# A vision tower with a two-of-eight mixture of experts on one core: Haar product halved and placed behind the first embedding tile, first expert product on both row halves of the array

## Chip, cores, metric

One Trainium2 chip, one core. The time is device microseconds of one execution. Before the change the median of 3 runs is 194.29 us (192.36 to 196.11).

## What is computed

The input is 16 images of 3 x 96 x 96 in float32. The reference, cut to what matters:

```
loc  = dwconv(gelu(conv16x16(x)))                 # patches: 6 x 6 x 16 images = 576 pixels, 192 channels
g    = gelu(conv1x1(wavelet_packet(x, 4 levels))) # Haar packet of each 16 x 16 patch: 256 bands x 3 colours
glob = conv1x1(gelu(dwconv(g)))
h    = (1 - gate) * loc + gate * glob
h    = relu(dwconv(h)); h = relu(dwconv(h)); h = dwconv(loc + h)
h    = layernorm(h) with a class token;  h = layernorm(h + attention(h))
top2 = two largest of softmax(h @ gate_w)         # 8 experts, weights renormalised
y_e  = gelu(h @ w1[e] + b1[e]) @ w2[e] + b2[e]    # 192 -> 768 -> 192
out  = layernorm(h + sum over top2 of weight * y_e + spectral term)
```

## The kernel before

The code is written per engine, with semaphores between the engines. Channels lie on partitions in the first half: 192 channels are 128 + 64, and the 64 left of `loc` and of `glob` share one tile, so an embedding has three tiles (m = 0, 1, 2) of 128 channels. Pixels are cut in two halves g = 0, 1 of 288. All matrices are float32, and each float32 matmul stands in the trace as two records of a weight load (PEld) and two of a matmul (PE).

**Start.** SyncE issues the loads `had_s` (Haar matrix), `embed` (local patch weights), four of `x_s` (two pixel halves, each in two halves of the contraction), `pw_s`, `layout_s`, `route_s`; ScalarE issues `w1t_s` (the global branch's 1x1 weights), `vecs`, `id_s` and nine small ones. TensorE runs warming products on zeros (L965: 4 of 128 x 256; L968: 12 of 64 rows x 128, alternately on the lower rows LO into bank 0 and the upper rows HI into bank 1). Then 8 products (L974) multiply the Haar matrix by `w1t_s`, which turns the wavelet packet and its 1x1 convolution into one matrix of pixels by channels; ScalarE copies it into `embed` beside the patch weights (`had_cp`, L525 and L527). `embed_half(g)` (L978 to L988) runs tiles m = 0, 1, 2 of six products each; tile 0 needs only the patch weights, tiles 1 and 2 of the first half need the copies. ScalarE takes each tile out with a gelu (L546) and scales it for the middle tap (L553); VectorE then adds the other eight taps of the depthwise convolution (L746), in the order (0,0), (0,1), (0,2) with (1,0), (1,1) with (1,2), where a pair is (g, m). TensorE's pointwise products follow.

**Between.** Three fusion convolutions, the layer norms, the attention as an affine map, and the routing to slots: every token goes to two slots, the slots are sorted by expert into S = 16 tiles of 128. GpSimd sends the token rows to their slots in memory by 10 indirect transfers (L483); the first NEAR = 2 tiles are instead picked by one-hot products (`pick_rows`, L1146), the others are turned by two transposes (`turn_rows`, L1167, L1168).

**Experts.** For each tile i: `take_rows` (ScalarE, L663) copies the turned rows out of PSUM to `xs` (128 x 256, the second 128 being 64 channels, a row of ones for the bias, zeros); `stage_w1` (VectorE, L881) copies the chosen expert's weights to `w1_cur` (128 x 1536); `first_product` (L1170 to L1180) runs 6 blocks of 128 hidden units with 2 contraction steps each, 12 matmuls of 128 x 128 x 128; `first_gelu` (ScalarE, L669) takes all 768 columns in one instruction; `second_product` (L1190) runs 6 products of 192 columns on `w2`; VectorE copies the result (L932) and GpSimd sends it to its place in memory (L491). On TensorE the order in the loop is first_product(i+1), turn_rows(i+2), second_product(i). At the end every token's two results are loaded and summed (L1223, L1224), normalised and stored. GpSimd also runs the spectral recurrence (L344 to L392) between its row sends and its result sends.

**Loads of the experts.** SyncE waits for `w1_zero` (GpSimd's memset of the padding rows, L420), then issues three loads per expert (L315, L316 and that of `w2`), one for the bias and the clearing of the slots.

## Time and profile before

| | |
|---|---|
| median of 3 runs | 194.29 us |
| profiled execution | 191.65 us |
| its span, first to last instruction | 189.8 us |
| TensorE matmul busy | 167.6 us (88%), 1072 records |
| ScalarE busy | 61.8 us (33%) |
| VectorE busy | 94.5 us (50%) |
| GpSimd busy | 102.5 us (54%) |
| mean granted TensorE clock | 0.972 |

A busy share of 88% says that TensorE rarely lacks a record; it doesn't say that a record less shortens the span. For that one reads the chain that ended last, and then the stage.

### The profile page before, as it was taken

Reading aid. Unit: us, or ns where it says so; the run is one execution under the profiler, and the core shown is the slowest. Engines: PE = TensorE matmul, PEld = TensorE weight load, DVE = VectorE, ACT = ScalarE, POOL = GpSimd, SP = SyncE. Lnnn points to the kernel's source line nnn. Section 1 sums busy time; section 2 is a strip of 40 time slices with the busy share of each in tenths; the row PEclk is TensorE's granted clock in tenths of the full one; section 3 lists DMA queues with packets and bytes.
Section 4 is the critical chain, followed back from the end, with each engine's and each line's share of the span. In section 5 each row is a group of like instructions: output and inputs, shape, how many; then the busy total and the mean of one; then the engine's idle time right before and its main releaser. Section 6 shows DMA issues by size and latency. Waiting matters only on the chain.

```text
span 189.8 us, 3187 instructions
## 1 busy us (share of the span) xinstructions
PE 167.6 (88%) x1072; PEld 145.5 (77%) x1072; DVE 94.5 (50%) x277; ACT 61.8 (33%) x147; POOL 102.5 (54%) x219
## 2 busy tenths in 40 slices
PE   7999998999996798129969899999999998999980
PEld 5777774568664586129969799999999988999960
DVE  1108899899878783685942032442222205201045
ACT  0453728675344455830021222222222022221000
POOL 1499957760004313108885778887897865322212
PEclk9999999999999999955999999999999999999999
DMA  5997059999999300002214900000001211000343
GB/s 178 338 398 280 0 165 313 312 300 281 292 288 380 112 0 5 0 2 83 83 69 113 303 1 3 0 2 3 0 0 45 82 65 41 24 22 24 87 146 96
DMA packets 13635, 23.44 MB, mean 123 GB/s; under 512 B 1788, under 2 KB 10001, under 8 KB 13491
## 3 DMA queue, kind: packets, MB, share of 16 engines
q1 hardware_dynamic: 10862, 18.68, 31.5%
q0 software_dynamic: 1248, 2.76, 4.0%
q10 hardware_dynamic: 1508, 1.80, 2.8%
q8 instruction: 9, 0.15, 0.4%
q14 instruction: 8, 0.06, 0.1%
HBM read 17.92 MB, written 5.31 MB: 122 GB/s over the span
## 4 chain that ended last, share of the span: by engine, by line
PE 78%; DVE 12%; DMA 3%; ACT 2%; issue 2%; POOL 2%; DVEq 0%; ACTq 0%; POOLq 0%
PE ps L1177 23%; PE ps L1190 17%; PE ps L1051 7%; DVE conv L746 6%; PE ps L986 6%; PE ps L1146 4%; PE ps L1112 2%; PE ps L974 2%; PE ps L965 2%; PE ps L994 2%; PE ps L1113 2%; DMA diag_s<-slot_results 2%; PE ps L995 1%; DMA slot_results<-arena,home 1%; POOL glob L467 1%
## 5 line engine op out<-in xcount | busy, mean ns | idle before, releaser
L1177 PE MATMUL ps<-conv 128*128 128x128 f32 x384 | 45.8, 276 | 2.5 <-ACT conv L663 2.5
L1177 PEld LDWEIGHTS ps<-conv 128*128 128x128 f32 x384 | 44.6, 192 | 3.3 <-ACT conv L663 3.1
L746 DVE SCALAR_TENSOR_TENSOR conv<-conv,vecs 128x240 f32<-128x240 f32 (+1 forms) x94 | 36.9, 455 | 7.3 <-ACT conv L553 6.8
L1190 PE MATMUL ps<-w_s,conv 128*128 x192 | 33.9, 327 | 1.2 <-issue 1.2
L932 DVE COPY arena<-ps 128x192 f32<-128x192 f32 x16 | 5.7, 358 | 53.5 <-PE ps L1190 44.8
L1190 PEld LDWEIGHTS ps<-w_s,conv 128*128 128x128 f32 x192 | 30.9, 190 | 1.6 <-issue 1.6
L663 ACT COPY conv<-ps 128x256 f32<-128x256 f32 x16 | 6.0, 372 | 66.6 <-PE ps L1168 43.6
L491 POOL DMA_INDIRECT slot_results<-arena,home x16 | 17.7, 1108 | 16.8 <-DVE arena L932 13.9
L986 PE MATMUL ps<-arena 128*128 128x288 f32 x72 | 17.7, 407 | 0.0
L483 POOL DMA_INDIRECT slot_rows<-sent,slots x10 | 11.9, 1193 | 10.4 <-DVE slots L856 7.6
L881 DVE COPY conv<-w_s 128x1536 f32 x16 | 15.7, 980 | 2.0 <-issue 2.0
L986 PEld LDWEIGHTS ps<-arena 128*128 128x128 f32 x72 | 13.6, 190 | 3.9 <-DMA arena<-in_x 0.3
L669 ACT ACTIVATE conv<-ps 128x768 f32<-128x768 f32 x16 | 13.0, 816 | 5.9 <-PE ps L1177 5.9
L467 POOL TENSOR_TENSOR glob<-conv 128x288 f32<-128x288 f32 (+1 forms) x4 | 3.8, 964 | 19.2 <-ACT conv L558 19.1
L412 POOL TENSOR_SCALAR diag_s<-id_s,vecs 128x128 f32<-128x128 f32 x18 | 10.5, 597 | 5.8 <-DMA id_s<-in_ident 5.8
L344 POOL TENSOR_TENSOR sw<-tr 64x2 f32<-64x2 f32 x37 | 9.1, 246 | 4.3 <-DMA slot_rows<-sent,slots 1.5
L348 POOL TENSOR_TENSOR tr<-sw 64x2 f32<-64x2 f32 x37 | 8.5, 231 | 2.9
L1146 PE MATMUL ps<-arena,sent 128*128 128x128 f32 x40 | 7.0, 351 | 3.5 <-DVE arena L862 3.5
L558 ACT ACTIVATE conv<-ps,vecs 128x288 f32<-128x288 f32 (+1 forms) x12 | 5.9, 498 | 10.9 <-PE ps L995 10.3
L1146 PEld LDWEIGHTS ps<-arena,sent 128*128 128x128 f32 x40 | 6.7, 262 | 3.6 <-issue 3.6
L746 DVE SCALAR_TENSOR_TENSOR conv<-glob,vecs,conv 128x240 f32<-128x240 f32 (+3 forms) x20 | 7.6, 439 | 1.9 <-POOL glob L467 1.8
L345 POOL TENSOR_TENSOR sw<-ar,tr 64x2 f32<-64x2 f32 x37 | 7.8, 212 | 0.0
(230 smaller groups left out, 251.3 us busy)
## 6 DMA issues: line engine op xcount, KB each, us to landing
w_s<-in_w SPq DMA_DIRECT2D x8, 576.0 KB, 13.3
w_s<-in_w SPq DMA_DIRECT2D x8, 384.0 KB
slot_rows<-zero SPq DMA_DIRECT2D x1, 2048.0 KB, 21.4
arena<-in_x SPq DMA_DIRECT2D x4, 432.0 KB, 9.5
w_s<-in_w SPq DMA_DIRECT2D x8, 192.0 KB
pw_s<-in_pw SPq DMA_DIRECT2D x1, 1152.0 KB, 11.3
arena<-slot_rows SPq DMA_DIRECT2D x1, 1024.0 KB, 7.4
route_s<-in_route SPq DMA_DIRECT2D x1, 579.5 KB, 11.2
```

The costliest lines, as they stand in the source:

```text
L344: nc.gpsimd.tensor_tensor(sw[:, 0, :], tr[:, i, :], tr[:, i + 1, :], ALU.add).then_inc(p_done, 1)
L412: nc.gpsimd.tensor_scalar(diag[:, f, t, m, :], id_s[:], vecs[:, tap:tap + 1], None, ALU.mult).then_inc(diag_rdy, 1)
L483: nc.gpsimd.indirect_dma_start(out=xd, out_offset=bass.IndirectOffsetOnAxis(ap=slots[0:w, c, t:t + 1], axis=0), in_=sent[0:w, c, t, :], in ...
L491: nc.gpsimd.indirect_dma_start(out=yd, out_offset=bass.IndirectOffsetOnAxis(ap=home[:, i:i + 1], axis=0), in_=xg[:, i, 0:D], in_offset=Non ...
L669: nc.scalar.activation(hT[:, i % 2, :], p1_ps[i % 2], ACT.Gelu_apprx_tanh).then_inc(hT_rdy, 1)
L746: ins = nc.vector.scalar_tensor_tensor(out=o, in0=a, scalar=w, in1=o, op0=ALU.mult, op1=ALU.add)
L881: nc.vector.tensor_copy(w1_cur[:, i % 2, :], w1_flat[:, bass.ds(expert * (2 * F), 2 * F)]).then_inc(w1_cur_rdy, 1)
L986: last = mm(ps[:, 4 * g + m, 0:HPX], embed[:, k, m * P:(m + 1) * P], x_s[:, k, g * HPX:(g + 1) * HPX], start=(k == 0), stop=(k == KT - 1))
L1051: last = mm(o[:, 1:G, x0 * HB:x1 * HB], mats[rows_, m, 0:rows_.stop], v[:, 0:G - 1, (x0 + dx) * HB:(x1 + dx) * HB], start=(m == 0), stop=( ...
L1146: last = mm(xg_ps[:, c * P:(c + 1) * P], ht[:, t, c * P:(c + 1) * P], oh[:, i, t, :], start=(t == 0), stop=(t == NT - 1))
L1177: last = mm(p1_ps[i % 2][:, c * P:(c + 1) * P], w1_cur[:, i % 2, k * F + c * P:k * F + (c + 1) * P], xs[:, i % 2, k * P:(k + 1) * P], star ...
L1190: last = mm(y_ps[i % 2], hT[:, i % 2, k * P:(k + 1) * P], w2_flat[:, bass.ds(expert * (FK * D) + k * D, D)], start=(k == 0), stop=(k == FK ...
```

## The change

Start: `had_s` shrinks to one 128 x 128 matrix (the Haar matrix's columns differ between its two halves only by sign), VectorE forms the sum and the difference of two arrangements of `w1t_s` (`pairs`), and 4 products replace 8. The order of loads changes, the small loads move from ScalarE to SyncE behind `route_s`, the warming row halves go from 12 to 6, tile (0,0) runs ahead of the Haar products, three products on zeros stand between them, and ScalarE's copies come after its work on tile (0,0). ScalarE also runs a one-element Gelu early.

Experts: the contraction of 192 is cut into three blocks of 64 in place of 128 + 64. Each tile of the array's rows (64 lower, 64 upper) works on its own block of 128 hidden units, in its own bank. `xs` gets a third part with the blocks swapped between the halves; the weights come packed from the host as 128 x 1152, and the bias in 6 more columns that the gelu adds.

```diff
 x loads: SyncE issues plw, x(0), then w1t_s and had_s, then x(1), pw, layout, route, and then what ScalarE issued:
+                if g == 0:
+                    sp.dma_start(w1t_s[:], w1t).then_inc(d_had, 16)
+                    sp.dma_start(had_s[:], had).then_inc(d_had, 16)
-            sp.wait_ge(w1_zero, 1)
             for e in range(E):
-                sp.dma_start(w1_s[:, e, 0, :], w1[e, 0:P, :]).then_inc(d_w1, 16)
-                sp.dma_start(w1_s[LO, e, 1, :], w1[e, P:D, :]).then_inc(d_w1, 16)
+                sp.dma_start(w1_s[:, e, :], w1[:, e, :]).then_inc(d_w1, 16)
                 sp.dma_start(w2_s[:, e, :, :], w2[e]).then_inc(d_w2, 16)
-            nc.gpsimd.memset(w1_s[HI, :, 1, :], 0.0).then_inc(w1_zero, 1)
 ScalarE:
+            act.wait_ge(zeroed, 1)
+            nc.scalar.activation(warm[:], zero[:, 0:1], ACT.Gelu)
                     middle_tap(g, t, A, V["dw1"])
+                    if (g, t) == (0, 0):
+                        haar_out()
...
-                nc.scalar.copy(xs[:, i % 2, :], xg_ps).then_inc(xs_rdy, 1)
+                nc.scalar.copy(xs[:, i % 2, 0:2 * P], xg_ps).then_inc(xs_rdy, 1)
+                nc.scalar.copy(xs[LO, i % 2, 2 * P:], xg_ps[HI, P:]).then_inc(xs_rdy, 1)
+                nc.scalar.copy(xs[HI, i % 2, 2 * P:], xg_ps[LO, 0:P]).then_inc(xs_rdy, 1)
...
-                nc.scalar.activation(hT[:, i % 2, :], p1_ps[i % 2], ACT.Gelu_apprx_tanh).then_inc(hT_rdy, 1)
+                for c in range(FK):
+                    nc.scalar.activation(hT[:, i % 2, c * P:(c + 1) * P],
+                                         p1_ps[i % 2][c % 2][:, c // 2 * P:(c // 2 + 1) * P], ACT.Gelu_apprx_tanh,
+                                         bias=w1_cur[:, i % 2, W1C - FK + c:W1C - FK + c + 1]).then_inc(hT_rdy, 1)
 VectorE (W1C = 1158):
+            dve.wait_ge(d_had, 32)
+            for pt, op in enumerate((ALU.add, ALU.subtract)):
+                nc.vector.tensor_tensor(pairs[:, pt, :], w1t_s[:, 0, :], w1t_s[:, 1, :], op).then_inc(paired, 1)
...
                 if i >= 2:
-                    dve.wait_ge(p1_mm, i - 1)
+                    dve.wait_ge(hT_rdy, FK * (i - 1))
                 nc.vector.tensor_copy(w1_cur[:, i % 2, :],
-                                      w1_flat[:, bass.ds(expert * (2 * F), 2 * F)]).then_inc(w1_cur_rdy, 1)
+                                      w1_flat[:, bass.ds(expert * W1C, W1C)]).then_inc(w1_cur_rdy, 1)
 TensorE:
-            for k in range(6):
+            for k in range(3):
                 for b, r in enumerate((LO, HI)):
                     mm(ps[:, b, 0:P], zero[r, 0:P], zero[r, 0:P], start=True, stop=True)
...
+            def haar():
+                for pt in range(2):
+                    b = 4 + 2 * pt
+                    pe.wait_ge(paired, pt + 1)
+                    mm(ps[:, b, 0:2 * D], had_s[:], pairs[:, pt, 0:2 * D], start=True, stop=True)
+                    mm(ps[:, b + 1, 0:D], had_s[:], pairs[:, pt, 2 * D:], start=True, stop=True).then_inc(had_mm, 1)
...
-            embed_half(0)
-            embed_half(1)
+            embed_tile(0, 0)
+            for k in range(3):
+                mm(ps[:, 4, 0:XW], zero[:, 0:P], zero[:], start=True, stop=True)
+            haar()
+            embed_tile(0, 1)
+            embed_tile(0, 2)
+            for m in range(3):
+                embed_tile(1, m)
...
-                for c in range(FK):
-                    for k in range(2):
-                        last = mm(p1_ps[i % 2][:, c * P:(c + 1) * P],
-                                  w1_cur[:, i % 2, k * F + c * P:k * F + (c + 1) * P],
-                                  xs[:, i % 2, k * P:(k + 1) * P], start=(k == 0), stop=(k == 1))
+                for c in range(FK // 2):
+                    for k in range(3):
+                        for h, r in enumerate((LO, HI)):
+                            last = mm(p1_ps[i % 2][h][:, c * P:(c + 1) * P],
+                                      w1_cur[r, i % 2, (3 * c + k) * P:(3 * c + k + 1) * P],
+                                      xs[r, i % 2, k * P:(k + 1) * P], start=(k == 0), stop=(k == 2))
```

## Rows read from the trace of the kernel before

**Rows 1.** The page: shares of the chain that ended last, by line.

```profile
PE ps L1177 23%; PE ps L1190 17%; PE ps L1051 7%; DVE conv L746 6%; PE ps L986 6%; PE ps L1146 4%; PE ps L1112 2%; PE ps L974 2%; PE ps L965 2%; PE ps L994 2%; PE ps L1113 2%; DMA diag_s<-slot_results 2%; PE ps L995 1%; DMA slot_results<-arena,home 1%; POOL glob L467 1%
```

**Rows 2.** Timeline, one expert tile (start us, us, instruction, idle before).

```profile
123.24 2.84 PE L1177 MATMUL ps<-conv 128*128 128x128 f32 x24
126.14 2.12 PE L1190 MATMUL ps<-w_s,conv 128*128 x12
128.09 0.27 PE L1177 MATMUL ps<-conv 128*128 128x128 f32 x1
126.34 0.37 ACT L663 COPY conv<-ps 128x256 f32<-128x256 f32 x1 [3.76 <-PE ps L1168]
126.61 0.82 ACT L669 ACTIVATE conv<-ps 128x768 f32<-128x768 f32 x1
```

**Rows 3.** Timeline, TensorE, warming products on row halves and what follows.

```profile
5.36 1.17 PE L968 MATMUL ps<-zero 64*128 64x128 f32 x18
6.37 0.28 PE L968 MATMUL ps<-zero 64*128 64x128 f32 x2
6.57 0.59 PE L974 MATMUL ps<-w1t_s,had_s 128*128 128x384 f32 x1
7.00 0.49 PE L974 MATMUL ps<-w1t_s,had_s 128*128 128x384 f32 x1
```

**Rows 4.** Timeline, TensorE, single records where the array's tile changes.

```profile
47.94 0.33 PE L1051 MATMUL ps<-conv,diag_s 128*128 128x200 f32 x1
48.20 0.41 PE L1051 MATMUL ps<-conv,diag_s 64*64 64x240 f32 x1
```

**Rows 5.** Timeline, ScalarE, instructions one behind the other.

```profile
77.42 2.87 ACT L651 ACTIVATE sent<-zc,root 128x192 f32<-128x192 f32 x8 [0.34 <-POOL root L475]
47.04 0.78 ACT L563 ACTIVATE conv<-ps,vecs 64x144 f32<-64x144 f32 x2
42.16 0.37 ACT L608 COPY xf<-ps 128x256 f32<-128x256 f32 x1
42.42 0.36 ACT L609 COPY xf<-ps 64x256 f32<-64x256 f32 x1
```

**Rows 6.** Timeline, the second expert tile's rows and its product.

```profile
95.28 0.61 PE L1146 MATMUL ps<-arena,sent 128*128 128x128 f32 x4
97.01 0.37 ACT L663 COPY conv<-ps 128x256 f32<-128x256 f32 x1 [6.41 <-PE ps L1146]
97.44 0.38 PE L1177 MATMUL ps<-conv 128*128 128x128 f32 x1 [1.55 <-ACT conv L663]
```

**Rows 7.** Timeline, end of the experts; last row of the page's groups.

```profile
171.33 4.07 PE L1190 MATMUL ps<-w_s,conv 128*128 x24
171.53 0.81 ACT L669 ACTIVATE conv<-ps 128x768 f32<-128x768 f32 x1 [3.54 <-PE ps L1177]
142.64 1.55 POOL L491 DMA_INDIRECT slot_results<-arena,home  x1 [0.18 <-issue]
...
L491 POOL DMA_INDIRECT slot_results<-arena,home x16 | 17.7, 1108 | 16.8 <-DVE arena L932 13.9
```

**Rows 8.** Stretches: us, busy of PE, PEld, DVE, ACT, POOL, clock, DMA share, GB/s.

```profile
0.00:2.80 2.80, 1.62 (x4) 1.35 (x5) 0.77 (x5) 0.00 (x0) 0.85 (x10) 1.00 0.30 48
75.50:78.10 2.60, 0.00 (x0) 0.00 (x0) 1.36 (x8) 2.13 (x8) 0.85 (x1) 1.00 0.00 0
80.30:85.50 5.20, 1.62 (x7) 1.56 (x7) 4.33 (x22) 1.72 (x3) 0.48 (x1) 0.50 0.01 2
```

**Rows 9.** Timeline, TensorE and VectorE, the embedding; an addition of two tiles.

```profile
10.55 17.74 PE L986 MATMUL ps<-arena 128*128 128x288 f32 x72
12.02 0.51 PE L986 MATMUL ps<-arena 128*128 128x288 f32 x1
93.97 0.34 DVE L903 TENSOR_TENSOR ow<-ow,bkr 73x192 f32<-73x192 f32 x1
23.61 11.91 DVE L746 SCALAR_TENSOR_TENSOR conv<-conv,vecs 128x200 f32<-128x200 f32 x31 [0.37 <-ACT conv L553]
```

More of the change, by code:

```diff
@@ L39 @@
 FK = F // P
+W1C = 3 * (F // 2) + FK
 EPS = 1e-5
@@ L66, with tower @@
 NROUTE = R_POW + S
-def tower(nc, x, vec, rows, had, w1t, plw, pw, projw, cls, ident, layout, route, w1, b1, w2, b2, outw, xd, yd, out):
+def tower(nc, x, vec, rows, had, w1t, plw, pw, projw, cls, ident, layout, route, w1, w2, b2, outw, xd, yd, out):
     with ExitStack() as ctx:
@@ L82, in tower @@
         rowb = sb("rowb", [P, 2 * D + E])
-        had_s = sb("had_s", [P, 2, 256])
+        had_s = sb("had_s", [P, P])
         w1t_s = sb("w1t_s", [P, 2, CIN * D])
+        pairs = sb("pairs", [P, 2, CIN * D])
         arena = sb("arena", [P, KT * (NPX + 2 * D)])
@@ L195, in tower @@
         tap_mm = sem("tap_mm")
+        paired = sem("paired")
         had_mm = sem("had_mm")
@@ L284, in tower @@
         rank_ps = ps[:, 2, 0:(NT + 1) * E].rearrange("p (t e) -> p t e", t=NT + 1)
-        p1_ps = (psf[:, 0:F], psf[:, 2 * 512:2 * 512 + F])
+        p1_ps = [[ps[:, 2 * r + h, 0:F // 2] for h in range(2)] for r in range(2)]
         xg_ps = ps[:, 4, 0:XW]
@@ L303, in _ @@
         def _(sp):
-            sp.dma_start(had_s[:], had).then_inc(d_had, 16)
             sp.dma_start(embed[:, :, 0:D], plw).then_inc(d_plw, 16)
@@ L312, in _ @@
             sp.dma_start(route_s[:], route).then_inc(d_route, 16)
-            sp.wait_ge(w1_zero, 1)
+            sp.dma_start(proj_s[:], projw[:, 0:2 * D].rearrange("p (t d) -> p t d", t=2)).then_inc(d_proj, 16)
+            sp.dma_start(projb_s[:], projw[0:1, 2 * D:3 * D]).then_inc(d_proj, 16)
+            sp.dma_start(cls_s[LAST:LAST + B, :], cls.to_broadcast([B, D])).then_inc(d_cls, 16)
+            sp.dma_start(rowb[:], rows[0:1, 0:2 * D + E].to_broadcast([P, 2 * D + E])).then_inc(d_rows, 16)
+            sp.wait_ge(ow_zero, 2)
+            bk_row = rows[0:1, 2 * D + E:3 * D + E]
+            for f in range(2):
+                sp.dma_start(ow[32 * f:32 * f + B, :], outw[f:f + 1, :].to_broadcast([B, D])).then_inc(d_ffn, 16)
+                sp.dma_start(bkr[32 * f:32 * f + B, :], bk_row.to_broadcast([B, D])).then_inc(d_ffn, 16)
+            sp.dma_start(ow[64:64 + E, :], b2).then_inc(d_ffn, 16)
+            sp.dma_start(ow[SPEC - 1:SPEC, :], rows[0:1, 3 * D + E:4 * D + E]).then_inc(d_ffn, 16)
+            sp.dma_start(bkr[SPEC - 1:SPEC, :], bk_row).then_inc(d_ffn, 16)
             for e in range(E):
-                sp.dma_start(w1_s[:, e, 0, :], w1[e, 0:P, :]).then_inc(d_w1, 16)
-                sp.dma_start(w1_s[LO, e, 1, :], w1[e, P:D, :]).then_inc(d_w1, 16)
+                sp.dma_start(w1_s[:, e, :], w1[:, e, :]).then_inc(d_w1, 16)
                 sp.dma_start(w2_s[:, e, :, :], w2[e]).then_inc(d_w2, 16)
-            sp.dma_start(w1_s[DB:DB + 1, :, 1, :], b1).then_inc(d_w1, 16)
             sp.wait_ge(zeroed, 1)
@@ L1142, in pick_rows @@
                 if i:
-                    pe.wait_ge(xs_rdy, i)
+                    pe.wait_ge(xs_rdy, 3 * i)
                 for c in range(2):
                     for t in range(NT):
-                        last = mm(xg_ps[:, c * P:(c + 1) * P], ht[:, t, c * P:(c + 1) * P], oh[:, i, t, :],
+                        last = mm(xg_ps[:, c * P:(c + 1) * P], ht[:, t, c * DB:c * DB + P], oh[:, i, t, :],
                                   start=(t == 0), stop=(t == NT - 1))
@@ L1287 @@
     w1t = t["pg_w1"].reshape(D, 256, CIN)
-    w1t = np.concatenate([w1t[P:], w1t[:P]]).transpose(1, 2, 0).reshape(2, P, CIN * D).transpose(1, 0, 2)
-    had = haar_matrix().reshape(2, P, 256).transpose(1, 0, 2)
+    w1t = np.concatenate([w1t[P:], w1t[:P]]).transpose(1, 2, 0).reshape(P, 2, CIN * D)
+    had = haar_matrix()[::2, :P]
     pw = np.zeros((P, 6, 2, D), f32)
@@ L1303 @@
     ident = np.eye(P, dtype=f32)
+    w1 = t["f_w1"].reshape(E, 3, DB, FK // 2, 2, P).transpose(4, 2, 0, 3, 1, 5)
+    w1 = np.concatenate([w1[0], w1[1][:, :, :, [1, 2, 0]]]).reshape(P, E, 3 * (F // 2))
+    w1 = np.concatenate([w1, t["f_b1"].reshape(E, FK, P).transpose(2, 0, 1)], 2)
     rr = np.arange(P)
```

77 lines of the change are left out of this document (27 added, 50 removed).

## The prediction

> **What bounds the kernel now.** I read the page's chain of waits first, then the timeline of one expert tile, then the start. In the chain the two expert products lead, L1177 and L1190, 40% of the span, all on TensorE [rows 1]. The reader should see in one tile that TensorE runs without a gap: the first product's 24 records last from 123.24 to 125.92, the two transposes follow, the second product runs from 126.14 to 128.09, and then the next first product starts; a period of 4.85 us, in which ScalarE works 1.1 us and waits for the rest [rows 2]. A record of 128 columns costs 0.112 us there ((2.84 - 0.27) / 23). So a shorter first product shortens the span, once per tile, and ScalarE has room. In the start the embedding runs 17.7 us on TensorE without a gap, and the depthwise series that ends the stage starts at 23.61, after it had waited for tile (1,0) of the embedding [rows 9]: what counts there is when TensorE ends tile (1,0).
>
> **Experts, the product.** Twelve matmuls of two records become 18 of two, in 9 pairs of a lower and an upper row half. The only operation of this form in the trace is the warming product: 18 records in 1.17 us, so 9 starts, (1.17 - 0.27) / 8 = 0.112 us from one couple of records to the next [rows 3]. Two half-height records cost what one full one costs. The product is then 18 couples x 0.112 = 2.01 us against 2.68: **0.67 us less per tile**, 10.7 us over 16. Those rows worked on zeros, hence the rival below.
>
> **Experts, the change of tile shape.** The first product now uses the array as 64 rows, the transposes and the second product as 128. What this costs is in two places. The last couple of warming records starts at 6.37, should be followed at 6.48, and the full-height L974 starts at 6.57; its second record comes 0.43 us later where 384 columns take 0.32: 0.09 + 0.11 = 0.20 us [rows 3]. Going down, the 64-row record starts 0.26 us behind a full one of 200 columns, which takes 0.17: 0.09 again, to which 0.11 comes for a weight load of 128 columns that nothing covers any more [rows 4]. Each tile has one change down and one up where TensorE had no gap: **0.40 us given back**. Bounds: 0.09 each if the loads were covered (0.18), 0.40 as measured; I take 0.40, since one of its two rows is this very shape. Net 0.27 us per tile in the steady part, and the period becomes 4.58.
>
> **ScalarE and VectorE in the steady part.** `take_rows` goes from one copy to three. Copies one behind the other start 0.26 us apart [rows 5]; 128 columns fewer make that 0.16 to 0.26, so the rows are ready 0.33 to 0.5 us later. The gelu goes from 0.82 us to six instructions with a bias column. Lower price of one: the eight scaled activations of 192 columns start (2.87 - 0.44) / 7 = 0.35 us apart, less 64 columns at 0.87 ns ((816 - 372) / 512), 0.29; upper: the two with a bias of 144 columns start 0.40 apart [rows 5]. Six: 1.9 to 2.4 us, I take 1.9, the row without a change of partitions. The Trainium skill (ScalarE: Activation LUTs, What ACT_TABLE_LOAD costs) gives 186 ns + 0.833 ns a column, 93 for a pointer operand and 93 of overlap; by that one gelu is an estimated 0.29 and the sum is the same. ScalarE's work becomes 2.7 us of 4.58. The rows taken 0.3 us after the transposes are ready 1.1 us after them, the next first product asks at 2.4; the gelu is done at about 3.0 and the second product asks at 4.9. Cost nothing, covered by TensorE. `stage_w1` now waits for the gelu, not the product, some 2 us later, with VectorE's copy of the previous result already behind it; it copies a quarter less than 0.96 us and has 2.9 us of room.
>
> **Experts, the first four tiles.** TensorE waits here for the copies: 97.01 to 97.44, and the same for tiles 2 and 3 [rows 6]. Four times 0.33 for the longer copies is -1.3; four products +2.7; five changes of shape -1.0; the second product of tile 1 directly follows that of tile 0 and waits some 0.2 for its gelu. Sum **+0.2**. The copy at 97.01 came 1.1 us later than the usual 0.3 us after the last record (which started at 95.61, the fourth of the row); why is not seen, and whether it returns is in the range. Twelve tiles x 0.27 = **+3.3**. At the end tile 15's gelu starts 0.2 us after its product [rows 7] and takes 1.9; the second product of tile 14 covers 2.15: **-0.2**, up to -0.7 with the dearer gelu.
>
> **After and beside the experts.** GpSimd starts sending results at 142.64 and has 16 of 1.11 us plus 0.3 between them [rows 7], about 163 to 165, while the last result comes near 171: still hidden. Its memset of the weights' padding (5 us) goes, and the expert weights no longer wait for it; they landed long before use. The small loads moved behind `route_s` on SyncE's queue arrive near 19 us in place of 12; their first users, GpSimd's row gains and TensorE's attention product at 28, cover that.
>
> **Start.** Loads begin to flow at 2.8 us [rows 8]. By the shapes, had, w1t, plw, x(0) and all of ScalarE's loads are 2.92 MB, and the second half of x(0) was there at 12.02 [rows 9]: 317 GB/s. Now plw, vecs, ident and x(0) are 1.60 MB: first half at 6.5, second at 7.9, w1t and had (2.26 MB) at 9.9. Tile (0,0) runs 6.5 to 9.5, the three zero products (6 records of 0.21) to 10.8, by when VectorE has the first `pairs` (an addition of 192 columns takes 0.34 [rows 9], one of 576 0.34 to 1.0), the four Haar products 1.9 us (half of 3.9) to 12.7. Tile (0,1) began at 13.58, three us after 10.55. Gain 0.9; with a delay of landing 0.3. I take **+0.6**; bounds -0.5 (loads later by one transfer) and +1.2. VectorE's early start is lost, since it waits for tile (0,1) and then (1,0).
>
> **Sum.** 0.6 + 0.2 + 3.3 - 0.2 = 3.9 us. The profiled execution took 191.65 (span 189.8), so 187.8 by its own time. It was 2.6 below the median of the runs shown; from 194.29 the forecast is **190.4**. About 2%, 3.9 us, is what a measurement of this kernel can tell from no change: the forecast lies on that line.
>
> **Rivals.**
> A. *The change of shape is free* where weights of the other shape can be loaded ahead. Then 31 changes x 0.2 = 6.2 us more: 184.2. Against it [rows 3, 4]. The Trainium skill (TensorEngine Tiling (Array Packing), Key Properties) says that changing the tiling mode drains TensorE, which is against this rival too and agrees with the 0.09 us. Chance 0.11.
> B. *Row halves don't run side by side on real data* (ends slower). Place: the 18 couples of the first product. It decides from 0.125 us a couple: 288 couples x 0.0135 = 3.9 us eats the whole gain. Fully one after the other (0.223) it costs 32 us: 222. For it: those rows had zeros and no accumulation; against it: couples start together and the halves write different banks. Chance 0.08, half of it beyond 2%.
> C. *The clock falls at the start*, since warming ends 0.7 us earlier and TensorE then waits 0.6 us and more for x. It stayed at full in 2.6 us without any record and fell only after that [rows 8]. Price: 4 to 5 us at half speed, 2.4: 192.8. Chance 0.06.
> D. *ScalarE's chain binds*: from 0.6 us a gelu on its end passes 4.9. At 0.7 the period is 4.9, no better than before: 194. Chance 0.06.
>
> **Numbers.** The forecast has 0.69; its own range is 188.3 to 192.8 (copy at 97.01 back or not 1.1, start +0.6 / -1.1, gelu 0.5, runs 1). Of it about half is beyond 2%. Faster: 0.34 + A 0.11 = 0.45. Slower: B 0.05, D and C 0.03, unforeseen 0.02: 0.10. Same: 0.45. The range takes in C and part of A: 186.3 to 193.7.
>
> **What would show it.** First product 18 couples 0.112 apart, some 2.0 us; 0.09 us gap and 0.11 of weight load at each change; period 4.58. Gelus under 0.3 apart, hT ready before the second product asks. Tile (0,0) from 6.5. Wrong if the period is 4.2 (A) or above 4.8 (B, D), or if loads of x land after 9.

## The result

The kernel before took 193.54 us (median of 10 runs, 191.08 to 196.11), the changed one **196.63 us** (median of 10, 195.95 to 198.71). It is slower by 3.1 us, where 190.4 was forecast, and 196.63 lies outside the range. The ratio of 1.0241 (95% interval 1.0189 to 1.0293), like all ratios below, compares only executions in the faster of two states of a kernel and stands for 4.6 us; the profiles of e1, e5, e6 and e11 are of the slower state, so that from them only the places of signals, transfers and clock are read. The profiled execution took 196.31 us (span 194.5, mean granted clock 0.937) against 191.65 (189.8, 0.972), so 4.66 us are to be found between the two traces.

The page of the changed kernel, first the slices of the granted clock, then the chain that ended last, by engine and by line, then three groups (busy us, mean ns, idle time before and its releaser):

```profile
PEclk9999999999999999556956999999998799999999
...
PE 64%; DVE 10%; issue 7%; DMA 6%; ACT 5%; another core or an unknown queue 4%; POOL 2%; SPq 0%; ACTq 0%; DVEq 0%; POOLq 0%
PE ps L1194 19%; PE ps L1207 16%; PE ps L1061 6%; DVE conv L758 6%; PE ps L996 6%; DMA arena<-in_x 3%; PE ps L1183 2%; PE ps L1004 2%; DMA diag_s<-slot_results 2%; PE ps L1128 1%; PE ps L1005 1%; PE ps L1129 1%; DMA slot_results<-arena,home 1%; POOL glob L478 1%
...
L1194 PE MATMUL ps<-conv 64*128 64x128 f32 x576 | 40.1, 295 | 10.1 <-ACT conv L668 6.9
...
L675 ACT ACTIVATE conv<-ps,conv 128x128 f32<-128x128 f32 x96 | 26.5, 375 | 4.5 <-PE ps L1194 4.2
...
L893 DVE COPY conv<-w_s 128x1158 f32 x16 | 12.6, 785 | 21.4 <-ACT conv L675 19.5
```

The first product has fallen from 23% of the chain [rows 1] to 19%, as meant. But 4% now stand under an unknown releaser and 7% under "issue", time in which an engine waited for nothing that the profile shows. More than half of that 7%, 7.93 us before 90.13, is ScalarE's wait for the first picking of rows, which the kernel before has too (its copy at 90.23 has 7.93 us idle ahead of it, put down there to TensorE); it is no loss. And the clock has two notches that the kernel before lacks, at slices 21 and 22 (from 98 us) and at 31 and 32 (from 149 us).

**The steady tile is as forecast.** The timeline of TensorE, then of ScalarE, over one expert tile; they answer to [rows 2]:

```profile
118.73 2.28 PE L1194 MATMUL ps<-conv 64*128 64x128 f32 x36
120.94 0.33 PE L1183 MATMUL ps<-id_s,arena 128*128 128x128 f32 x1
121.10 0.27 PE L1184 MATMUL ps<-id_s,arena 128*128 128x128 f32 x1
121.21 2.12 PE L1207 MATMUL ps<-w_s,conv 128*128 x12
123.26 2.28 PE L1194 MATMUL ps<-conv 64*128 64x128 f32 x36
...
121.41 0.37 ACT L666 COPY conv<-ps 128x256 f32<-128x256 f32 x1 [1.91 <-PE ps L1184]
121.81 0.26 ACT L667 COPY conv<-ps 64x128 f32<-64x128 f32 x1
122.09 0.26 ACT L668 COPY conv<-ps 64x128 f32<-64x128 f32 x1
```

The period is 123.26 - 118.73 = 4.53 us against 4.85. From the first product to the second it is 2.48, against 2.90 (126.14 - 123.24), and from the second to the next first one 2.05, against 1.95: 0.42 won and 0.10 given back.

**The loss is in two pauses.** The chain of waits over the first one (start us, us, what):

```profile
91.07 8.73 another core or an unknown queue
99.80 0.02 issue
99.82 0.37 ACT conv L666
...
100.81 4.21 PE ps L1194 x36
```

and over the second one:

```profile
144.03 1.95 PE ps L1207 x12
145.98 3.17 issue
149.15 3.91 PE ps L1194 x36
```

TensorE's second picking of rows ended at 95.96, and ScalarE's copy, which waits for that product's signal and for nothing else that was late, began at 99.82: **3.9 us late**, where 0.04 is usual. In the kernel before it ended at 95.89 and the copy came at 97.01, the 1.1 us that the prediction saw [rows 6]. In the second one the transposes of tile 10 had ended at 144.0 and ScalarE's copy came at 148.16; the second product that ended at 146.0 was taken up by VectorE at 151.1:

```profile
148.16 0.37 ACT L666 COPY conv<-ps 128x256 f32<-128x256 f32 x1 [6.01 <-remote]
151.11 0.36 DVE L944 COPY arena<-ps 128x192 f32<-128x192 f32 x1 [7.90 <-remote]
```

Two engines saw TensorE's signals late. ScalarE's own signal was not: its last copy ended at 149.10, in the same burst of transfers (see below), and TensorE started at 149.15. TensorE stood still for 3.17 us, waiting for the copies of tile 10's rows. The clock fell to half at 98.20, while TensorE stood still from 95.96 to 100.81, and at 149.40, right behind the second standstill; the rows of the stretches (us, then busy of PE, PEld, DVE, ACT, POOL, then the clock) are

```profile
98.20:105.00 6.80, 4.19 (x37) 3.96 (x37) 0.77 (x1) 2.55 (x9) 4.30 (x22) 0.50 0.60 174
105.00:149.40 44.40, 39.18 (x420) 35.90 (x420) 11.21 (x28) 21.54 (x77) 35.64 (x124) 1.00 0.10 35
149.40:152.80 3.40, 3.40 (x36) 3.40 (x34) 1.04 (x2) 1.38 (x6) 1.31 (x2) 0.50 0.08 29
```

so that the first products there took 4.21 and 3.91 us in place of 2.21. The two pauses cost 3.8 + 2.0 and 3.2 + 1.7: 10.7 us. The kernel before has a second pause too, which I had not looked at. Its chain there:

```profile
155.39 0.33 PE ps L1190 x2
155.72 0.39 issue
156.10 0.58 PE ps L1190 x2
156.68 0.83 issue
157.52 1.46 PE ps L1190 x8
```

A second product of 1.95 us took 3.59, 1.6 us more, with 1.1 in the first pause: 2.7 us, and the clock stayed full. The difference, 8.0 us, less the 4.66 that the kernel lost, leaves **3.3 us that the rest of the change wins**. This holds for these two executions; the second pause is not always so short with the old experts (see e1).

**What goes on beside the pauses.** The timeline of GpSimd in the changed kernel, the row transfers (L494) and the result transfers (L502), in brackets the idle time before each:

```profile
84.92 1.33 POOL L494 DMA_INDIRECT slot_rows<-sent,slots  x1 [7.63 <-DVE slots L868]
86.54 0.96 POOL L494 DMA_INDIRECT slot_rows<-sent,slots  x1 [0.30 <-issue]
...
91.83 1.53 POOL L494 DMA_INDIRECT slot_rows<-sent,slots  x1 [0.30 <-issue]
...
97.47 0.92 POOL L494 DMA_INDIRECT slot_rows<-sent,slots  x1 [0.30 <-issue]
...
139.60 1.13 POOL L502 DMA_INDIRECT slot_results<-arena,home  x1 [0.18 <-issue]
...
148.70 0.96 POOL L502 DMA_INDIRECT slot_results<-arena,home  x1 [0.30 <-issue]
151.75 1.23 POOL L502 DMA_INDIRECT slot_results<-arena,home  x1 [2.08 <-DVE arena L944]
```

Ten row transfers go out one behind the other from 84.92 to 98.39, most of them 1.27 us apart (1.39 on average), and eight result transfers from 139.60 to 149.66, as the results had queued up. Both pauses lie in the later half of such a burst and end 1.4 us after its last transfer (99.8 and 151.1). In the kernel before, ten result transfers run from 142.64 [rows 7] to 156.08, and its second pause ends at 157.5. Beside the late copy at 97.01 it has this row transfer:

```profile
95.45 1.77 POOL L483 DMA_INDIRECT slot_rows<-sent,slots  x1 [0.30 <-issue]
```

**Theory G**: while GpSimd issues indirect transfers back to back, the signals of TensorE's finished products are held back. The experiments test this one against what else could hold a signal.

### The profile page after: what moved, and what is told of

Same layout as the page of the kernel before. It is cut to its first block, busy times and chain, and to the rows that moved or that the text cites. A ratio compares the mean times of both kernels' runs of the same rounds, so it can differ in the third digit from the quotient of the medians.

```text
span 194.5 us, 3647 instructions
## 1 busy us (share of the span) xinstructions
PE 165.3 (85%) x1250; PEld 138.7 (71%) x1250; DVE 93.6 (48%) x279; ACT 85.0 (44%) x260; POOL 88.9 (46%) x218
## 4 chain that ended last, share of the span: by engine, by line
PE 64%; DVE 10%; issue 7%; DMA 6%; ACT 5%; another core or an unknown queue 4%; POOL 2%; SPq 0%; ACTq 0%; DVEq 0%; POOLq 0%
PE ps L1194 19%; PE ps L1207 16%; PE ps L1061 6%; DVE conv L758 6%; PE ps L996 6%; DMA arena<-in_x 3%; PE ps L1183 2%; PE ps L1004 2%; DMA diag_s<-slot_results 2%; PE ps L1128 1%; PE ps L1005 1%; PE ps L1129 1%; DMA slot_results<-arena,home 1%; POOL glob L478 1%
## 5 line engine op out<-in xcount | busy, mean ns | idle before, releaser
L1194 PE MATMUL ps<-conv 64*128 64x128 f32 x576 | 40.1, 295 | 10.1 <-ACT conv L668 6.9
L1194 PEld LDWEIGHTS ps<-conv 64*128 64x128 f32 x576 | 37.0, 205 | 13.9 <-ACT conv L668 7.6
L675 ACT ACTIVATE conv<-ps,conv 128x128 f32<-128x128 f32 x96 | 26.5, 375 | 4.5 <-PE ps L1194 4.2
L502 POOL DMA_INDIRECT slot_results<-arena,home x16 | 16.6, 1039 | 25.5 <-DVE arena L944 23.2
L893 DVE COPY conv<-w_s 128x1158 f32 x16 | 12.6, 785 | 21.4 <-ACT conv L675 19.5
L494 POOL DMA_INDIRECT slot_rows<-sent,slots x10 | 10.7, 1073 | 10.4 <-DVE slots L868 7.6
L425 POOL TENSOR_SCALAR diag_s<-id_s,vecs 128x128 f32<-128x128 f32 x18 | 11.5, 654 | 3.9 <-DMA id_s<-in_ident 3.9
L357 POOL TENSOR_TENSOR sw<-tr 64x2 f32<-64x2 f32 x37 | 7.7, 207 | 4.3 <-DMA slot_rows<-sent,slots 1.5
L361 POOL TENSOR_TENSOR tr<-sw 64x2 f32<-64x2 f32 x37 | 7.9, 214 | 2.9
L547 ACT ACTIVATE conv<-ps,vecs 128x288 f32<-128x288 f32 x6 | 3.0, 500 | 13.5 <-PE ps L996 13.5
```

The costliest lines, as they stand in the source:

```text
L361: nc.gpsimd.tensor_tensor(tr[:, i + 2, :], sw[:, 0, :], sw[:, 1, :], ALU.add).then_inc(p_done, 1)
L425: nc.gpsimd.tensor_scalar(diag[:, f, t, m, :], id_s[:], vecs[:, tap:tap + 1], None, ALU.mult).then_inc(diag_rdy, 1)
L494: nc.gpsimd.indirect_dma_start(out=xd, out_offset=bass.IndirectOffsetOnAxis(ap=slots[0:w, c, t:t + 1], axis=0), in_=sent[0:w, c, t, :], in ...
L502: nc.gpsimd.indirect_dma_start(out=yd, out_offset=bass.IndirectOffsetOnAxis(ap=home[:, i:i + 1], axis=0), in_=xg[:, i, 0:D], in_offset=Non ...
L675: nc.scalar.activation(hT[:, i % 2, c * P:(c + 1) * P], p1_ps[i % 2][c % 2][:, c // 2 * P:(c // 2 + 1) * P], ACT.Gelu_apprx_tanh, bias=w1_ ...
L893: nc.vector.tensor_copy(w1_cur[:, i % 2, :], w1_flat[:, bass.ds(expert * W1C, W1C)]).then_inc(w1_cur_rdy, 1)
```

## The experiments

Ratios are to the kernel before, run on the same chip; in brackets the 95% interval. "Late" is the time from the end of the product to the copy that waits for it alone. T(1) is the second picking of rows.

**Which part loses.** e1 is the kernel before with the start of the change alone, e2 with the experts' part alone.

> The kernel before with the start of the change alone (loads, halved Haar product, tile (0,0) first); the experts stay as they were. The changed kernel's trace has TensorE standing still twice in the experts, with 438 and 888 matmul records behind it; in the kernel before the same happens, much shorter, at 440 and 886 to 888. Theory C (count): these pauses come at fixed counts of TensorE's records, every 448, and are long where the 64-row product issues 36 records in 2.0 us. Then this kernel, whose first product is the old one, has short pauses and takes 0.3 us less than the kernel before. Theory R (the loads): the earlier loads and the longer queue of SyncE make the pauses. Then it takes 3 to 5 us more than before.

> The kernel before with the experts' part alone, the start as it was. Theory C: the loss is all here, 3 to 4 us more than before, with pauses of about 4 us at the 440th and 888th record. Theory R: 3 to 4 us less than before (period 4.53 against 4.85 over twelve tiles), pauses as before.

e1: 194.67 us, 1.0016 [0.9968, 1.0064]. e2: 197.41 us, 1.0227 [1.0142, 1.0312], with the copy for T(1) again at its late place:

```profile
99.81 0.37 ACT L658 COPY conv<-ps 128x256 f32<-128x256 f32 x1 [8.77 <-remote]
```

The loss is all in the experts' part. The start is worth nothing that can be measured. In e1's profile, with the experts of the kernel before, T(1) was 0.8 late, but the second pause was a long one: the signals of the transposes of tile 12 and of a second product came 4.0 and 5.0 us late, and the clock was at half for 3.4 us.

```profile
148.33 7.74 another core or an unknown queue
```

So the second pause can be long with the old experts too. The first differs by kernel: T(1) was 0.7 to 1.1 late in the four traces of the old experts without a wait in the rows (before, e1, e12, e18), and 2.6 to 4.3 in nine of the ten of the changed experts with the ten row transfers unbroken (e8 has 1.3).

**Is it a number of records?** e3 puts 20 small products, 40 records, ahead of the experts:

```
             pe.wait_ge(padded, 11)
...
+            pe.wait_ge(root_rdy, 3)
+            for k in range(10):
+                for b, r in ((0, LO), (2, HI)):
+                    mm(ps[:, b, 0:P], zero[r, 0:P], zero[r, 0:P], start=True, stop=True)
```

> The changed kernel with 20 more products on zeros (10 couples of row halves, 40 records) in the stretch where TensorE waits for the product of the vertical sums (75 to 78 us). Theory C: both pauses come 40 records earlier in the work, so the first falls inside the first expert's first product (its 36 records are numbers 424 to 460 now), which then lasts 4 us or more, and the second product-picking starts after it; the second pause comes almost a tile earlier. A rival that ties the pauses to the place (GpSimd's sends of rows to memory) or to a clock time: the pause stays behind the second picking, near 96 us. Time within 1 us of the changed kernel unless the clock stays up.

196.94 us, 1.0215 [1.0148, 1.0283]. The first pause came behind the same product, at record 478 in place of 438, 4.3 us late. A fixed count of records falls.

**Is it the dense records of row halves?** e4 leaves the upper row half out of the first product, so it has half the records at the same starts, and its gelus read the lower bank twice (the hidden units of the upper half are left out):

```
-                        for h, r in enumerate((LO, HI)):
+                        for h, r in enumerate((LO,)):
```

> The changed kernel with only the lower half of each couple in the experts' first product (the upper half's hidden blocks are left out, the gelus read the lower bank twice): the same 18 starts of 0.112 us, half the records. Theory D (density): a pause is long because TensorE issues two loads and two matmuls in 0.112 us; here pauses are 1 to 2 us and the time is 8 us or more below the changed kernel, near 187. If only the count matters and not the density: the first pause comes at the end of the second tile's product, the second near the last tile, each about 4 us. If the pauses come from neither, they stay at 96 and 146 us.

197.1 us, 1.0199 [1.0114, 1.0284]. T(1) was 3.8 late, nearly as in the changed kernel, so the first pause doesn't come from the number of records. The second was shorter (signals 1.6 and 2.6 late), but the clock was at half from 100.4 to 107.2 and from 114.1 to 124.3, the second time behind two standstills of TensorE of 1.0 us each.

**Do VectorE's copies end it?** In the kernel before, two copies of VectorE ran at 95.5 and 96.2 and GpSimd's transfer beside them took 1.77 us; T(1)'s signal came near its end. In the changed kernel the copy of the weights for tile 2 waits for the gelus, so it is missing there. e5 adds such a copy (128x1152); e6 leaves e5's out and makes each result transfer wait until the one before it has landed; e8 is both.

```
+            own(nc.vector.tensor_copy(pairs[:].rearrange("p t c -> p (t c)"), w1_flat[:, 0:2 * CIN * D]))   # e5, e8
...
                 pool.wait_ge(y_rdy, i + 1)
+                if i:                                                                                     # e6, e8
+                    pool.wait_ge(d_yd, 16 * i)
```

> The changed kernel with one more VectorE copy of 128 x 1152 (0.77 us, its result is used by nothing) behind the copy of the combination weights, at about 95.7 us, where the old kernel staged the third tile's weights. Theory G: TensorE's signals are held back while GpSimd sends one indirect transfer after another and come through about 1.3 us behind the last, or when a VectorE copy stalls GpSimd. Then the second tile's copy on ScalarE, 99.8 us in the changed kernel, comes at about 97, as in the old one; with 3 us less idle TensorE may keep its full clock, and the time falls 3 to 5 us. Rival: GpSimd has nothing to do with it (something in the three-part copies, the banks or the waits of the changed experts holds the signal). Then the copy stays at 99.8 and the time is as before this edit or 0.5 us more.

> The changed kernel with GpSimd waiting, before each of the 16 result sends, until the one before has landed (some 2.6 us apart in place of 1.27). Theory G: the second pause (144 to 149 us) goes, with its half clock: 4 to 5 us less, about 192; the first stays. If only the number of sends in flight matters, the same. Rival: the pause has nothing to do with the sends: nothing changes, or the later sends add 0 to 2 us at the end.

> The two edits on GpSimd's bursts together on the changed kernel: VectorE's extra copy at 95.7 us and the paced result sends. Theory G: both gains add up, 7 to 9 us below the changed kernel, near 188, below the kernel before. Rival: no gain.

e5: 197.76 us, 1.021 [1.0144, 1.0276]; T(1) 2.9 late. e6: 206.81 us, 1.0603 [1.0482, 1.0725]; T(1) 3.5 late, but the **second pause is gone**: no signal was late in its place, and the experts ended at 175.0 in place of 180.0. All that was lost behind them, in GpSimd's queue:

```profile
187.87 0.96 POOL L504 DMA_INDIRECT slot_results<-arena,home  x1 [2.12 <-DMA slot_results<-arena,home]
190.95 0.96 POOL L504 DMA_INDIRECT slot_results<-arena,home  x1 [2.12 <-DMA slot_results<-arena,home]
```

A transfer that waits for the one before costs 3.07 us, and the last left 16 us after the experts had ended. e8: 207.84 us, 1.0733 [1.0668, 1.0799]; T(1) 1.3 late, no second pause, the clock full from 92.5 to 181.3. With the same copy T(1) was 1.3 late in e8 and 2.9 in e5 (4.0 in e10 below): whether a copy of VectorE ends the hold is not settled by these.

**Without GpSimd's row transfers.** e7 sends the rows by ten plain transfers of SyncE, to places in order and not by slot (the rows that the experts get are others):

```
-                    nc.gpsimd.indirect_dma_start(out=xd, ..., in_=sent[0:w, c, t, :], ...).then_inc(d_sent, 16)
...
+                    sp.dma_start(xd[r:r + w, :], sent[0:w, c, t, :]).then_inc(d_sent, 16)
```

> The changed kernel with the ten indirect row sends of GpSimd replaced by ten plain transfers of SyncE, in token order (so all but the first two tiles hold the wrong tokens; the amount of work is the same). GpSimd then starts its recurrence about 10 us earlier and has fewer results queued when it is done. Theory G: no pause near 96 to 99 us, the clock stays up there, and the second pause is shorter or gone: 188 or less. Rival (the memory writes themselves or TensorE's own stream hold the signals): the first pause stays at 96 us.

191.96 us, 0.9924 [0.9889, 0.9959]. The **first pause is gone**; T(1)'s copy starts at once:

```profile
95.65 0.37 ACT L669 COPY conv<-ps 128x256 f32<-128x256 f32 x1 [4.84 <-PE ps L1165]
```

The clock stayed full from 89.6 to 147.6. The second pause, whose burst was left as it is, was even longer (a signal 5.2 late, half clock 147.6 to 154.5). Two different bursts, each with its own pause, and each pause goes with its burst: theory G holds. As the rows were still written to memory here, by SyncE, it is not the writing of rows as such that holds the signal.

**A break in place of an end.** e9 stages the weights as early as the kernel before (the biases go to a small buffer of their own), e10 adds e5's copy and lets only each third result transfer wait, e11 is e9 with e10's waits and one wait among the row transfers.

```
                 if i >= 2:                                      # e9, e10, e11, VectorE
-                    dve.wait_ge(hT_rdy, FK * (i - 1))
+                    dve.wait_ge(p1_mm, i - 1)
+                if i >= 4:
+                    dve.wait_ge(hT_rdy, FK * (i - 3))
+                nc.vector.tensor_copy(bcur[:, i % 4, :], ...).then_inc(b_rdy, 1)
...
                 w = min(P, K1 - t * P)                          # e11, GpSimd, rows
+                if t in (3,):
+                    pool.wait_ge(d_sent, 32 * t)
...
                 pool.wait_ge(y_rdy, i + 1)                      # e10, e11, GpSimd, results
+                if i and i % 3 == 0:
+                    pool.wait_ge(d_yd, 16 * i)
```

> After, with the six biases of a tile copied by VectorE into a small buffer of four tiles' depth, so that the copy of the weights for tile i waits for the first product of tile i-2 (as in the kernel before) and not for its gelus. Theory G (TensorE's signals are held while GpSimd issues indirect transfers back to back, and a long VectorE copy breaks the hold): if the signal of F(0) comes near its due time (93.5), the copy for tile 2 runs at 94 to 96, T(1)'s signal is late by 1 to 1.5 us instead of 3.86, the clock stays full there, and the kernel gains 3 to 4 us on the changed one: 192.5 to 194. If F(0)'s signal is still held to 99.6, the copy cannot come earlier either, and the time stays at 196 to 197: the longer pause then isn't due to this wait alone. Rival H (the pauses have nothing to do with VectorE's copies): 196 to 197 with F(0)'s signal in time. Pause 2 (T signal 4.1 late at 144) stays under all.

> The kernel of e9 with the extra VectorE copy (128x1152) of e5 and e8 ahead of the experts, and each third result transfer waits for the landing of all before it (every one did in e6). Theory G: the queue of results is worked off at about 1.9 us a transfer (two at 1.27 and one at 3.07), so that it has caught up by 165 and the end waits for nothing; pause 2 is cut into pieces of at most 2.5 us and pause 1 is 1.3 late as in e8; experts' last signal near 173, kernel 189 to 191, ratio 0.97 to 0.985 against before. If three transfers in a row are enough to hold the signals for as long as ten were, pause 2 stays and the time is 193 to 195. Rival (the pauses come from the landing of the transfers, not from issuing them): no change against e5, 196 to 197.

> The kernel of e9, with one wait in the row transfers (the seventh waits until the first six have landed) and each third result transfer waiting as in e10; no extra VectorE copy. Theory G: F(0)'s signal (due 93.5) comes within 1 us, the rows are all sent 1.8 us later (100.2 instead of 98.4), T(1) is late by at most 2; turn of tile 2 then waits for the rows until 104.5 to 105; kernel 189.5 to 192. Rival (the wait only moves the hold): T(1) late by 3 or more, 194 to 197.

e9: 199.21 us, 1.0364 [1.0254, 1.0474] from four runs that lie far apart (195.75 to 206.17); T(1) was 2.6 late and the clock at half behind it as before, so the changed wait of the weights' copy is at most a part of the longer pause. Why it lost more, I can't say. e10: 194.22 us, 1.0114 [1.0056, 1.0172]; T(1) 4.0 late in spite of the copy, the second pause in pieces of 0.9, 2.0 and 0.7. e11: 189.95 us, 0.9857 [0.978, 0.9933]; T(1) in time, later signals 1.6, 2.1 and 2.2 late.

**The waits alone, in both kernels.** e13 is the changed kernel with e11's two kinds of wait and nothing else; e14 the kernel before with the same; e15 the changed kernel with the row wait alone; e17 with the result waits alone; e12 and e18 (one kernel) the kernel before with the result waits alone.

> The kernel before, with each third result transfer waiting for the landing of all before it. Its own pause at 150 to 157 (signals late by 1.3 to 5.05, TensorE idle 1.87 us) goes. Theory G: 1.5 to 2.5 us faster than before (191 to 192), since only idle time and no half clock is won; if it stays at 193.5, the loss of the old kernel there was covered.

> The changed kernel with the two kinds of wait of e11 alone (the seventh row transfer waits for the landing of six, each third result transfer for all before it), and without e9's early copy of the weights. Theory G: both long pauses are gone, 188.5 to 191 as e11, ratio 0.975 to 0.99. Rival (e11's gain needs the early copy of the weights too): 192 to 195.

> The kernel before with the same two kinds of wait. If the forecast was right but for the pauses, the change is worth 3 to 4 us between two kernels that both have short pauses: this kernel at 191.5 to 193.5, e13 3 to 4 below it. Rival: the waits win 5 or more here too (188 or less), and the change would then be worth nothing even without the pauses; e12 (191.8 with half of it) speaks against.

> The changed kernel with the one wait in the row transfers alone. Theory G: pause 1 goes (3.9 us late, and 2.0 us of half clock, less some 2 us that the rows then come too late), pause 2 stays: 193 to 195. Rival (pause 2 grows by what pause 1 gives): 196 to 197.

> The changed kernel with the waits in the result transfers alone (each third for the landing of all before it): the counterpart of e12. Theory G: pause 2 goes (4.1 late and 1.7 us of half clock), pause 1 stays whole (3.9 late, then 2.0 us of half clock): 191.5 to 193.5, some 4 us under the changed kernel. Rival (pause 1 alone is the loss, and pause 2 costs no more than in the kernel before): 195 to 196.5.

> The kernel of e12 once more, on the same chip as e17. If the two pauses are the whole loss of the change, e17 is 0 to 2 us above it with pause 1 still in, and e13 (188.4) was 3.4 under it with both gone. Expected at 191 to 192.5.

| waits | kernel before | changed kernel |
|---|---|---|
| none | 1 | 1.0241 [1.0189, 1.0293] |
| results | 0.9966 [0.9928, 1.0003], again 0.999 [0.9955, 1.0025] | 1.0109 [1.0063, 1.0156] (194.76 us) |
| rows | not run | 1.006 [1.002, 1.0099] (193.12 us) |
| both | 1.0136 [1.0051, 1.022] (194.65 us) | **0.9841 [0.9791, 0.9891] (188.39 us)** |

e13 beats both kernels, by 1.6% and by 3.9% (0.9841 / 1.0241 = 0.961). Its ScalarE and GpSimd in the place of the first pause, and its clock in the experts' stage:

```profile
95.83 0.37 ACT L670 COPY conv<-ps 128x256 f32<-128x256 f32 x1 [4.84 <-PE ps L1166]
...
91.63 1.53 POOL L496 DMA_INDIRECT slot_rows<-sent,slots  x1 [0.30 <-issue]
94.83 0.96 POOL L496 DMA_INDIRECT slot_rows<-sent,slots  x1 [1.67 <-DVE ar L927]
...
90.20:185.70 95.50, 84.74 (x873) 77.56 (x871) 28.56 (x79) 40.69 (x144) 56.88 (x161) 1.00 0.18 60
```

One gap of 1.67 us among ten transfers (the copy at 95.83 against 99.82), and the clock doesn't fall again before the end. Short holds stayed. The longest is behind tile 1's product:

```profile
96.82 3.74 PE ps L1198 x36
```

that is 2.2 us of product and 1.5 of waiting for its signal; behind the transposes and the first product of tile 15 signals came 1.2 and 1.1 late and TensorE stood still for 0.3 and 1.0 us. In e15 the second pause stayed (a signal 5.3 late, half clock 153.0 to 159.8), in e17 the first (3.7 late, half clock 98.0 to 104.8), while its second burst, broken in threes, still held signals for 1.3, 2.6 and 0.7 us without a fall of the clock: the waits work each on its own burst. Alone they give 3.5 us (e15) and 2.6 us (e17) of the changed kernel's time, together 7.7. That is 1.6 us more than the two by themselves, but the intervals of the four ratios, added in squares, make this 1.6 uncertain by 1.8.

e12 gave less than the 1.5 to 2.5 us that I expected. Its second pause was gone, but the sixteenth transfer is one of those that wait, and this wait stands on the chain behind the experts: the last copy of VectorE came at 175.03, the last transfer only 2.0 us later, where the kernel before and e13 have 0.6.

```profile
175.03 0.36 DVE L934 COPY arena<-ps 128x192 f32<-128x192 f32 x1 [1.59 <-PE ps L1192]
...
177.04 0.95 POOL L493 DMA_INDIRECT slot_results<-arena,home  x1 [2.37 <-DMA slot_results<-arena,home]
```

That gave back 1.4 us in e12, 1.3 in e18 and 1.5 in e14. In e13 the transfer before had landed in time, so the same wait cost nothing.

e14 fell short of what I expected too: T(1) was in time, but the row wait cost more than it gave. Its chain shows that the rows come too late for tile 2:

```profile
100.41 2.34 DMA slot_rows<-sent,slots
...
102.76 2.02 DMA arena<-slot_rows
...
104.83 0.33 PE ps L1171
```

TensorE stood still for 1.67 us there, and the experts, from the first copy to the last, took 84.2 us against 83.8 in e12 and 83.3 in e18. Behind them the clock fell to half from 182.7 to 186.1, and the twelve records of the sums there took 3.9 us in place of 2.2, 1.7 us more. e18 has such a stretch too, of 1.3 us more, e12 has none. The rest of the 3 us to e12 is not placed.

The comparison of each kernel with the best waits tried on it is 0.9841 against 0.998 (mean of e12 and e18), 1.4%, or **2.7 us, uncertain by 1.1**. It is not the change alone, as the same waits left different rests. The holds left in e13 cost 1.5 + 0.3 + 1.0 = 2.8 us. In e12 T(1) and the last wait cost 0.7 + 1.4, in e18 they cost 1.0 + 1.3, with 1.3 of half clock behind. Taking these out on both sides leaves, as an estimate, 2.7 + 2.8 - 2.1 = 3.4 us by e12's trace and 2.7 + 2.8 - 3.6 = 1.9 by e18's: **2 to 3.4 us for the change itself**, with the 3.3 of the two traces above inside. Waits that spare the last transfer were not tried on the kernel before, nor the row wait alone.

**Gap or landing?** e16 puts a GpSimd memset behind each row transfer of the changed kernel; nothing waits for a landing.

```
                         in_=sent[0:w, c, t, :], in_offset=None).then_inc(d_sent, 16)
+                    nc.gpsimd.memset(pairs[:, 0, 0:512], 0.0).then_inc(spaced, 1)
+                    pool.wait_ge(spaced, 2 * t + c + 1)
```

> The changed kernel with a GpSimd memset of 128x512 behind each row transfer, in place of any wait for a landing: the transfers stand some 0.5 us further apart, and nothing waits for their landing. If the signals are held because GpSimd issues without a break, pause 1 is gone or under 1.5 us (T(1) in time) though no landing is waited for. If what counts is how many transfers are under way or in the ring, T(1) is late by 3 or more, or the hold lasts until about 1.4 us after the last transfer. The time is 194 to 198 either way, as the rows come some 5 us later.

```profile
90.34 0.97 POOL L495 DMA_INDIRECT slot_rows<-sent,slots  x1 [0.28 <-POOL pairs L498]
91.31 0.54 POOL L498 MEMSET pairs<- 128x512 f32 x1
92.13 0.97 POOL L495 DMA_INDIRECT slot_rows<-sent,slots  x1 [0.28 <-POOL pairs L498]
...
96.08 0.37 ACT L669 COPY conv<-ps 128x256 f32<-128x256 f32 x1 [4.84 <-PE ps L1165]
```

T(1) is in time: 0.5 us of other work between the transfers, one each 1.8 us in place of 1.27, is enough, and no landing has to be waited for. Whether the gap counts or only the slower rate, this doesn't tell. The kernel took 199.95 us, 1.0493 [1.0399, 1.0587]: the rows left 4.3 us later (101.74 for the last transfer against 97.47), the clock fell to half from 106.8 to 117.0, and the second pause grew (a signal 6.5 late).

## Why the prediction was wrong

- **The step that failed** is the one on the copy at 97.01: "why is not seen, and whether it returns is in the range". I treated 1.1 us of unexplained lateness as a thing that comes back or not. It was the short form of a pause whose size is not fixed: 3.8 us here, with 2.0 of half clock behind it. It had GpSimd's burst beside it (the transfer at 95.45 above; rows 6 show TensorE and ScalarE alone), and I did not look for what ran beside it, nor for a second place; the one at 155 us lay in a stretch that I took for steady from one tile at 123 [rows 2], though the row of 142.64 shows where the second burst begins [rows 7]. The sum had nothing for either pause, and the range 1.1 us for the first. Missing in the sum, by the two traces: -8.0 us.
- **Rival C, the clock**: mechanism right, place wrong. Nothing fell at the start. The clock fell in the first and behind the second pause of the experts, which cost 3.7 us (2.0 + 1.7); in the profiled execution of the kernel before it stayed full over both.
- **The product**: right. 2.21 us to the transpose, where 2.01 + 0.20 was summed. The **shape change** gave back 0.67 - 0.32 = 0.35 of the forecast 0.40: 0.20 in these 2.21, 0.05 between the transposes (0.16 where 0.11 is usual) and 0.10 ahead of the next first product. Period 4.53 against 4.58: eleven steady tiles won 3.5 us, and the last first product, which no transposes follow, another 0.47 (2.21 against 2.68). Rivals A (4.2) and B (above 4.8) are out. The Trainium skill (TensorEngine Tiling (Array Packing), Key Properties) says that a change of tiling mode drains TensorE; the trace agrees, at 0.10 to 0.25 us a change.
- **ScalarE**: the gelus were cheaper than I took, six in 1.66 us, 0.26 apart, and rival D is out. The copies were dearer: starts 0.40 and 0.28 apart (121.41, 121.81, 122.09), so that the wait from transpose to product in tiles 2 and 3 rose from 0.85 to 1.41 us, 0.56 and not 0.33. Four times that is 0.9 us more than forecast, and the first four tiles gave about -0.5 apart from the pause, in place of +0.2.
- **The start**: tile (0,0) ran from 6.97 (forecast 6.5) and VectorE's series began at 23.31 in place of 23.61 [rows 9], 0.3 us of the forecast 0.6; e1 measured nothing.
- **The end**: the last two second products took 4.26 us in one piece, where 24 records at 0.163 (1.95 / 12) are 3.9: 0.35 us lost, 0.2 forecast. The parts, 0.3 - 0.5 + 3.5 + 0.5 - 0.35, make 3.4 us, against the 3.3 that the two traces leave.
- **GpSimd "still hidden"** was true of its time and wrong of its effect: of the result transfers only the last was on the chain, and yet they set when others' signals were seen. It was not earlier results that moved the burst from 142.64 to 139.60: GpSimd starts it when its recurrence is done, and that began 1.3 us earlier (99.87 against 101.15) and took 1.8 us less (39.6 against 41.3 us, to 139.4 and 142.5).

Without the pauses the gain, forecast at 3.9 us, is 3.3 by the traces; by the runs with breaks it is 2.7 as measured and 2 to 3.4 with their rests taken out.

**What stays open.** How the signals are held is not shown, nor why the same ten transfers held T(1) 1.1 us in the kernel before and 3.9 in the changed one, nor why the second pause was short in the profile of the kernel before and long in e1's. For T(1), the start of the change (e1), the number of records (e3, e4) and the wait of the weights' copy (e9) do not explain it. Each timed run lists the granted clock as well, so a part of the recording in the hold is not excluded. The Trainium skill (SBUF — State Buffer, Who interferes with whom) says that GpSimd contends with VectorE alone, over a pair of ports, and that TensorE waits for nobody. The first half agrees with the transfer at 91.83, which took 1.53 us beside VectorE's copy at 91.66, where most others took 0.92 to 1.09. The second half speaks of ports: the trace agrees in that TensorE's products ran on beside the transfers, but their signals came up to 3.9 and 5.1 us late.

## What to carry to other kernels

A small lateness at one place of a trace that nothing explains is a term of the sum, not noise: look what every other engine, GpSimd's queue above all, does in that stretch and in all later ones like it, before a change shifts them. Where GpSimd issues many indirect transfers one behind the other beside TensorE, break the burst once in three to six transfers, with a short piece of its own work or one wait for a landing, and look again: in the changed kernel, breaks in threes left holds of up to 2.6 us (e17). Leave the last transfer without a wait if the chain ends with it (1.3 to 1.5 us in e12, e14 and e18), and make sure that the transfers still go out before the chain needs what they bring. When two kernels are compared with such waits in both, look at what each wait still costs in each. A stretch called steady should be checked at its far end as well as at its first tile.

## What the runs showed of the hardware

- Signals of TensorE's finished products were seen up to 3.9 and 5.1 us late in the changed kernel's bursts of ten and eight indirect transfers, most 1.27 us apart, up to 5.3 in e15's ten and 6.5 in e16's nine, and until 1.4 us beyond the burst's end; with one each 1.8 us (e16) or one gap of 1.67 us behind the sixth (e13) T(1) was not late. In the middle of the changed kernel's second burst ScalarE's signal to TensorE was not late (149.10 to 149.15).
- An indirect transfer that waits for the landing of the one before goes out each 3.07 us, and lands 2.3 us after its start (e6).
- The granted clock stayed full in 3.6 us with 1.2 us of standstill (before, 155.4 to 159.0), and fell to half behind a standstill of 3.2 us and 2.2 us into one of 4.9 us (the changed kernel, 149.40 and 98.20); in e4 it was at half for 10 us (114.1 to 124.3) behind standstills of no more than 1.0 us.
